# Four graph layers on one core: attention rows fetched ahead and stored in order, two kinds of pass written out without loops

**Profile.** How to read it: one execution, slowest core, us unless ns; L and a number is a source line. 1 busy time by engine, 2 the same in 40 slices (tenths; PEclk the granted TensorE clock), 3 DMA queues, 4 the chain that set the end, 5 groups by cost and what they waited for, 6 DMA issues and landing times. The chain is left out here.

```text
span 6225.2 us, 88064 instructions
## 1 busy us (share of the span) xinstructions
PE 3322.0 (53%) x20872; PEld 2526.1 (41%) x20873; DVE 3566.1 (57%) x13168; ACT 1060.5 (17%) x3183; POOL 3413.7 (55%) x4209
## 2 busy tenths in 40 slices
PE   2000210015665666266628978978966778853333
PEld 1000110004454555255524545545665677752333
DVE  8000930049996777566767347346367678864444
ACT  0000000005552111011100000000014556620000
POOL 4776467726787777277710722713704553306775
PEclk9999995558886555555558878978988899975555
DMA  7000000005664333233337648847804444411112
GB/s 302 3 3 15 13 16 14 3 13 166 195 196 125 77 78 69 42 78 76 76 41 142 167 105 157 191 100 155 195 7 116 128 124 122 114 31 52 50 50 45
DMA packets 929472, 568.06 MB, mean 91 GB/s; under 512 B 598770, under 2 KB 873436, under 8 KB 925148
## 3 DMA queue, kind: packets, MB, share of 16 engines
q1 hardware_dynamic: 811868, 351.32, 23.0%
q0 software_dynamic: 117248, 212.96, 14.2%
HBM read 384.62 MB, written 179.43 MB: 91 GB/s over the span
## 5 line engine op out<-in xcount | busy, mean ns | idle before, releaser
L256 POOL DMA_INDIRECT recordsS<-sortS_rS,sortS_addrS x416 | 439.1, 1055 | 248.9 <-issue 124.3
L849 POOL DMA_INDIRECT fild_g<-table,fild_ring x416 | 425.5, 1023 | 258.8 <-ACT fild_ring L863 133.9
L849 POOL DMA_INDIRECT gatBp_g<-table_head,gatBp_ring x416 | 416.5, 1001 | 237.0 <-issue 119.2
L849 POOL DMA_INDIRECT gatAp_g<-table_heads,gatAp_ring x416 | 427.4, 1027 | 137.4 <-issue 123.7
L256 POOL DMA_INDIRECT recordsD<-sortD_rD,sortD_addrD x392 | 401.1, 1023 | 183.3 <-issue 119.1
L913 PE MATMUL fild_ps<-fild_g,fild_oh 128*128 128x128 f32 x832 | 213.2, 438 | 393.3 <-DMA fild_g<-table,fild_ring 307.2
L824 ACT CAST pairs_blk<-pairs_p_b 128x512 f16<-128x512 f32 x512 | 284.0, 587 | 723.5 <-PE pairs_p_b L811 715.1
L809 PE MATMUL pairs_p_b<-pairs_blk,pairs_oh 128*128 128x256 f16 x1024 | 291.2, 311 | 176.0 <-DVE pairs_oh L796 172.0
L913 PEld LDWEIGHTS fild_ps<-fild_g,fild_oh 128*128 128x128 f32 x832 | 185.2, 328 | 421.1 <-DVE fild_oh L965 166.0
L155 POOL DMA_INDIRECT gcn0e_held_attr<-in_edge_attr,recD x160 | 157.5, 984 | 311.6 <-POOLq L86 263.2
L155 POOL DMA_INDIRECT gcn2e_held_attr<-in_edge_attr,indexS x160 | 157.3, 983 | 252.4 <-POOLq L86 204.0
(11 more groups left out here) (682 smaller groups left out, 10252.9 us busy)
## 6 DMA issues: line engine op xcount, KB each, us to landing
gcnw_strip<-pairs SPq DMA_DIRECT2D x150, 800.0 KB, 6.3
pairs<-pairs_blk SPq DMA_DIRECT2D x768, 64.0 KB
pairs<-sortD_blank SPq DMA_DIRECT2D x27, 1600.0 KB, 38.2
attD_g<-attrD SPq DMA_DIRECT2D x104, 256.0 KB, 4.2
attS_g<-attrS SPq DMA_DIRECT2D x104, 256.0 KB, 3.7
pairs<-pairs_blk POOLq DMA_DIRECT2D x256, 64.0 KB
attrD<-pairs_held_attr POOLq DMA_DIRECT2D x58, 256.0 KB, 2.7
gatAp_rowb<-locD SPq DMA_DIRECT2D x104, 128.0 KB, 3.0
```

The lines of the kernel that those rows point to most:

```text
L256: pool.indirect_dma_start(self.rec_dram, bass.IndirectOffsetOnAxis(ap=self.addr[:, c:c + 1], axis=0), self.r[:, c, :], None, bounds_check= ...
L849: pool.indirect_dma_start(rows(u, k), None, table, bass.IndirectOffsetOnAxis(ap=ring[:, u, k:k + 1], axis=0)).then_inc(gathered[u], 16)
```

**Old kernel.**

| | us |
|---|---|
| median of 3 runs | 6225.8 (6222.57 to 6230.85) |
| the profiled execution | 6226.78 |
| its span, from the first to the last instruction | 6225.2 |
| stage: pair counting, from its first one-hot to its last | 1414.8 to 1915.6 |
| stage: first attention's pass, first to last one-hot | 1952.8 to 2501.2 |
| stage: second attention's pass, first to last one-hot | 2618.5 to 3159.4 (first and last sum) |
| stage: attribute pass D, first to last exponential | 4712.5 to 5130.2 |
| stage: attribute pass S, first to last exponential | 5147.0 to 5499.2 |
| stage: filter's sum, first to last one-hot | 5625.8 to 6173.3 |

**Task.**

```
proj = (x @ W).reshape(N, H, F)                       # first attention: H = 8, F = 16
scores = leaky_relu(s_src[src] + s_trg[trg] + s_tp)
exp_s = exp(scores - max(scores)); att = exp_s / segment_sum(exp_s, trg)[trg]
out = segment_sum(proj[src] * att, trg)

logits = sum(two_edge * node_attr[out_idx]) / sqrt(F) # attention over edge attributes, 2 x 50000 rows
agg = segment_sum(two_edge * softmax_per_node(logits), out_idx)

agg = segment_sum(weights * x[sender], receiver)      # filter layer
```

**Change tried.** The first attention's rows are no longer gathered in its pass. A second user of the fetch (`HeadFetch`) gathers them by D's order and stores them in `head_rows`: 56 groups in the pair counting in place of the 58 attribute groups, 48 in the pass itself ahead of their use; SP then loads each group with one DMA. The attribute groups are shared out anew: none in the pair counting, 24 in the first attention's pass, 43 in each source pass, 55 in `attD`. The first attention's pass and both attribute passes are written out without loops (`one_by_one`). In the attribute passes ACT takes over the node copies from POOL, and DVE's adds are reordered. `rowb` of both attentions is fp32 (from a second stored table, `loc32`). The filter's weighted one-hot is built by four operations of 128x128 in place of two of 128x512.

```diff
-FETCH = {"pairs": 58, "source": 40, "attention": 30}
-HOLD = {"pairs": 8, "source": 6, "attention": 4}
+FETCH = {"heads": 56, "heads late": NG - 56, "gat": 24, "source": 43, "attention": 55}
+HOLD = {"heads": 8, "heads late": 4, "gat": 4, "source": 6, "attention": 4}
...
+class HeadFetch(AttrFetch):
...
+    def index(self, n, t):
+        return self.C.rec["D"][:, t, 0:1].bitcast(I32)
...
+    def wait_stored(self, eng, n):
+        k = n - self.first
+        eng.wait_ge(self.put[k % HOLD[self.kind]], 16 * (k // HOLD[self.kind] + 1))
...
             for k, (t, n) in enumerate(TR):
                 sp.dma_start(C.loc["D"][t:t + n, :], loct[0:n, k, :]).then_inc(loc_stored, 16)
-            sp.wait_ge(loc_stored, 16 * len(TR))
+                sp.dma_start(C.loc32[t:t + n, :], loct32[0:n, k, :]).then_inc(loc_stored, 16)
+            sp.wait_ge(loc_stored, 2 * 16 * len(TR))
...
             for k, (t, n) in enumerate(TR):
+                nc.vector.tensor_copy(loct32[0:n, k, :], p_tr[0:n, k, :])
                 last = nc.vector.tensor_copy(loct[0:n, k, :], p_tr[0:n, k, :])
...
-                while done < (g + 1) * FETCH["pairs"] // NG_ITEMS:
-                    attr.step(pool, done)
+                while done < (g + 1) * FETCH["heads"] // NG_ITEMS:
+                    heads.step(pool, done)
...
-                one_hot(nc, C, side, oh[:, u], i, u).then_inc(raw_ready, 1)
-                dve.wait_ge(raw_ready, nth(i, u))
-                w = weights[:, tiles(i, u)].unsqueeze(2).to_broadcast([P, G, P])
-                nc.vector.tensor_tensor(oh[:, u], oh[:, u], w, ALU.mult).then_inc(oh_ready, 1)
+                for k in range(G):
+                    t = i * (U * G) + u * G + k
+                    last = nc.vector.tensor_scalar(oh[:, u, k, :], C.iota_row[:], C.rec[side][:, bass.ds(t, 1), 1],
+                                                   weights[:, bass.ds(t, 1)], ALU.is_equal, ALU.mult)
+                last.then_inc(oh_ready, 1)
...
-        rowb = ph.sb("rowb", [P, U, GS], BF16)
+        rowb = ph.sb("rowb", [P, U, GS])
...
+        if stored:
+            heads = HeadFetch(nc, C, ph, table, "heads late")
+            attr = AttrFetch(nc, C, ph, a, "gat", FIRST["gat"])
...
+                for k in range(FETCH["heads late"]):
+                    heads.step(pool, k)
...
+                for k in range(FETCH["gat"]):
+                    attr.step(pool, k)
+                heads.all_stored(pool)
+                attr.finish(pool)
...
+                for n in range(NG):
+                    i, u = n // U, n % U
+                    if i:
+                        sp.wait_ge(oht_ready, nth(i - 1, u))
+                    keys = C.loc32[n * G:(n + 1) * G, :].rearrange("t p -> (t p)").partition_broadcast(P)
+                    sp.dma_start(rowb[:, u, :], keys).then_inc(rows_loaded[u], 16)
+                    if i:
+                        sp.wait_ge(msg_ready, nth(i - 1, u))
+                    if n >= FIRST["heads late"]:
+                        heads.wait_stored(sp, n)
+                    sp.dma_start(g[:, u], head_group(C, n)).then_inc(gathered[u], 16)
...
+def one_by_one(step):
+
+    for n in range(NG):
+        step(n // U, n % U, before=n, left=NG - 1 - n)
...
             def step(i, u, before=U, left=U):
...
+                if left >= 1:
+                    penalty(*behind(i, u, 1))
+                if before >= 3:
                     back = behind(i, u, -3)
                     nt = node_tiles(dve, C, side, *back)
                     add(*back, nt, 0)
...
-            turns(dve, step)
+            one_by_one(step)
...
+            def take_nodes(i, u):
+                nt = node_tiles(act, C, side, i, u)
+                for k in range(G):
+                    last = nc.scalar.copy(hts[:, u % 2, k, :], ht[:, bass.ds(nt[k], 1), :].squeeze(1))
+                last.then_inc(hts_ready, 1)
...
                 if left >= 1:
+                    take_nodes(*behind(i, u, 1))
                     take_rows(*behind(i, u, 1))
```

More of the change, by code:

```diff
@@ L141, in __init__, with hold, group, gather @@
     def __init__(self, nc, C, ph, a, kind, first):
+        self.hold(nc, C, ph, kind, first, F)
+        self.table = a["edge_attr_256"].rearrange("e (s f) -> (e s) f", s=2)
+    def hold(self, nc, C, ph, kind, first, width):
         self.nc, self.C, self.kind, self.first = nc, C, kind, first
[L143 to L148, removed]
+        name = kind.replace(" ", "_")
+        self.held = ph.sb(f"held_{name}", [P, HOLD[kind], G, width])
+        self.landed = [ph.sem(f"landed_{name}{q}") for q in range(HOLD[kind])]
+        self.put = [ph.sem(f"put_{name}{q}") for q in range(HOLD[kind])]
+    def index(self, n, t):
+        return self.C.rec["D"][:, t, 4:5].bitcast(I32) if n < NG else self.C.index["S"][:, t:t + 1]
+    def group(self, n):
+        return attr_group(self.C, n)
+    def gather(self, pool, k):
         n = self.first + k
-        side, slot, turn = "DS"[n // NG], k % HOLD[self.kind], k // HOLD[self.kind]
-        if turn and q == 0:
+        slot, turn = k % HOLD[self.kind], k // HOLD[self.kind]
+        if turn:
             pool.wait_ge(self.put[slot], 16 * turn)
[L153 to L156, removed]
+        for q in range(G):
+            pool.indirect_dma_start(self.held[:, slot, q, :], None, self.table,
+                                    bass.IndirectOffsetOnAxis(ap=self.index(n, n % NG * G + q), axis=0)
+                                    ).then_inc(self.landed[slot], 16)
     def store(self, eng, k):
@@ L160, in store @@
         eng.wait_ge(self.landed[slot], 16 * G * (turn + 1))
-        eng.dma_start(attr_group(self.C, self.first + k), self.held[:, slot]).then_inc(self.put[slot], 16)
+        eng.dma_start(self.group(self.first + k), self.held[:, slot]).then_inc(self.put[slot], 16)
     def step(self, pool, k):
[L164 to L169, removed]
+        self.gather(pool, k)
+        if k >= LAG:
             self.store(pool, k - LAG)
@@ L1115, in _ @@
             match_keys(0, 0)
-            turns(dve, step)
+            in_turn(dve, step)
             nt = node_tiles(dve, C, "D", NG // U - 1, U - 1)
@@ L1131, in step @@
                 nc.scalar.copy(negm[:, bass.ds(i * U + u, 1)], nm[:, u:u + 1])
+            if stored:
+                for n in range(NG):
+                    step(n // U, n % U)
+                return
             for u in range(U):
@@ L1176, in _ @@
             turn_max(0, 1)
-            turns(pe, step)
+            in_turn(pe, step)
+def one_by_one(step):
+    for n in range(NG):
+        step(n // U, n % U, before=n, left=NG - 1 - n)
 def attention_pass(nc, C, name, a, side, ht, acc, run, cont):
@@ L1211, in attention_pass @@
         block = ph.block()
[L1213 to L1219, removed]
         if side == "D":
@@ L1225, in _ @@
             def _(pool):
[L1226 to L1231, removed]
+                for k in range(FETCH["attention"]):
+                    attr.step(pool, k)
                 attr.finish(pool)
-        else:
-            @block.gpsimd
-            def _(pool):
-                turns(pool, lambda i, u, before=U, left=U: take_nodes(pool, i, u, before))
         @block.sync
@@ L1246, in load @@
                 sp.dma_start(g[:, u, :, 0:F], rows).then_inc(gathered[u], 16)
-            for u in range(U):
-                load(0, u)
-            with sp.Fori(1, NG // U) as i:
-                for u in range(U):
+            for n in range(NG):
+                i, u = n // U, n % U
+                if i:
                     sp.wait_ge(pen_ready, nth(i - 1, u))
                     sp.wait_ge(acc_done, nth(i - 1, u))
-                    load(i, u)
+                load(i, u)
         @block.vector
@@ L1313, in step @@
                     add(*back, nt, 0)
-                if left >= 1:
-                    penalty(*behind(i, u, 1))
-                if adding:
-                    add(*back, nt, 1)
-                greatest(i, u, lambda: add(*back, nt, 2) if adding else None)
-                if adding:
-                    add(*back, nt, 3)
+                    greatest(i, u, lambda s: add(*back, nt, s))
+                else:
+                    greatest(i, u, lambda s: None)
             penalty(0, 0)
-            turns(dve, step)
+            one_by_one(step)
             for u in (U - 3, U - 2, U - 1):
@@ L1351, in step @@
                     take_weights(*behind(i, u, -1), before=before - 1)
+            take_nodes(0, 0)
             take_rows(0, 0)
-            turns(act, step)
+            one_by_one(step)
             take_weights(NG // U - 1, U - 1)
```

67 lines of the change are left out of this document (46 added, 21 removed).

**Effect.** Change in run time: -3.1%.

The changed kernel takes **6033.0 us** (median of 4 runs, 6029.4 to 6034.2), the kernel before 6225.1 in the same series; the ratio is 0.969, with a 95% interval of 0.967 to 0.971. The forecast was 6051. The profiled execution of the changed kernel took 6029.4 us, its span is 6027.8.

The account below looks back on a forecast made before the run. POOL's gathers were taken to pace the first attention and filter, latencies the attribute passes. Terms 2.6 - 111 - 57 + 8 - 17 = -174 gave 6051 us against the median; range 5985 to 6170, forecast's own 5990 to 6105.

Parts of the forecast that it names:

- the 4.25 of the sum: First attention's pass: DVE sets the pace at 4.25 us a group, from 4.23 less 0.13 plus 0.15 for fp32 keys.
- The transfers' rival: First attention: transfers at 195 GB/s set the pace, 4.7 us a group, only -65 there; total 6114, chance 0.16.
- 72 x 5.97 = 430 us, against 438: First attention: POOL's 72 fetch groups take 430 us, within the 438 of the pass plus POOL's lead.
- -111: First attention's pass: 103 groups at 4.25 us in place of 5.32, a change of -111 us, range -80 to -125.
- -57: Attribute pass D: 103 groups at 3.50 us, 361 us for 418, a change of -57 us.
- the turns' stall: Attribute pass D: DVE stands 6.9 us at each loop turn of eight groups, gone 11 times when written out.
- The chain of latencies: Attribute passes: dependent steps across engines take an estimated 7.0 us over two groups, the same as ACT's 3.50 a group.
- ACT's rival: Attribute passes: ACT's copies don't overlap and register loads add time, 4.1 us a group; D +5, S +70; total 6175, chance 0.13.
- ACT's idle time gone: Sign for both attribute passes: exponentials every 3.5 us, with ACT's 1.05 us of idle time a group used up.
- +8: Attribute pass S: 3.50 us a group from 3.42, 361 us for 352, +8 us, range -12 to +39.
- the mean of 982 from the pair counting: Filter's sum: POOL's 416 gathers fall from 1023 to the pair counting's 982 ns, -17 us, range 0 to -33.
- The slower rival: All three written-out passes: instruction streams stop as at the loop's turn, 269 us on top; total 6321, chance 0.06.

Follow-up runs that it names:

- the first combined kernel: Changed kernel with the old order of adds, 20 and 59 attribute groups (first attention, pass D), and pair-counting fetches over its first 244 items: 5956.9 us, ratio 0.957.

**Why the prediction held.**

The forecast's mechanism is the one that came; its sizes were a little small, and in three stages the total came closer than its terms. Its own range, 5990 to 6105, is not the sum of the ends that it names (6001 to 6130); the measured 6033 lies in both.

- *First attention.* DVE sets the pace as said. A group takes 4.06 us (one reduction to the next) for the 4.25 of the sum: the fp32 comparison costs 0.13 us (479 ns against 352), close to the 0.15 taken (the bounds given for it, +0.07 and +0.39, don't follow from the 45 ns that they start from), and straight-line code took 0.30 off a group (4.35 in a loop), not 0.13. That is not the whole of the gaps: DVE is still idle 18 of 400 us, 0.18 a group, where it was idle 39 of 430 in the loop, and its operations follow one another more closely. The transfers' rival fell: 218 GB/s at a share of 0.75, no wait.
- *POOL's cover there failed.* The step "72 x 5.97 = 430 us, against 438" is the wrong one: POOL's gathers took 1065 ns beside a DVE that hardly pauses, and its work from first gather to last store 446 us; DVE was done after 434. At the forecast's 4.25 us a group DVE would have ended some 21 us later, behind POOL's last store. So -119 beside -111 is in part luck: DVE gained 25 us more than forecast, and 17 of it went to the wait. Fewer fetches gave 15 of these back.
- *Attribute pass D.* -57 was near -62, and the turns' stall was its largest term: 69 us (417.7 to 348.7 with the loop moved), 6.3 a turn. But the reason given, that code has loops, is not the one: the stall goes by where the loop lies, and comes with the loading of its instructions. The rest is two terms of opposite sign: straight-line code, with the copies on ACT and the new shares of the fetch, gained another 14 us (348.7 to 334.8, both with the old adds), and the new order of adds took 21 of it back (355.7).
- *Both attribute passes.* Two estimates gave 3.50. The chain of latencies was right: 3.46 with the two adds in it, 3.24 without. ACT's was wrong, since its copies were priced by exponentials (1.18 for 0.80), and that it gave the same number is luck. So ACT's rival had no ground, and the sign "ACT's idle time gone" did not come: ACT waited 36 us in D and 41 in S for DVE's last step. S's +5 is the adds' price of 24 us (333.1 to 356.9) less the 19 that straight-line code gained, and so near +8 by luck.
- *Filter.* Right mechanism, size off: the mean of 982 from the pair counting was the wrong neighbour, 951 was measured. The Trainium skill ("SBUF — State Buffer", section "SBUF: two separate sides") would have had POOL's gathers held back by one-source fp32 operations in SBUF too, where they run in a two-port mode. Beside the filter's four of them the gathers take 951 ns, near their median of 944, and beside the bf16 comparison 1123 in place of 1067. For the fp32 form the measurement speaks against the rule, if this form, with its two pointer operands, runs in such a mode, which no row shows; the bf16 one agrees with it.
- *The slower rival*, code that is not there, did not appear in straight-line code: once under way, DVE's longest "issue" is 0.3 us in the first attention's pass and 2.1 in D, where such waits sum to 25 us over 104 groups. By the instruction packets it is, though, what stalls the loop.

The second source pass is 6 us longer in the changed kernel, 3 with fewer fetches and 1 in the first combined kernel. In the changed kernel PE waits some 4 us for the last strip of pairs there; what makes that load late stays open. So does what of the +1.7 us at the start of the first attention's pass is new code, and what the rest.

**What to carry to other kernels.**

Before a loop is written out because its turn stalls, move it by some hundred instructions and see whether the stall, and with it the packets on the instruction queues, goes away: the move alone was worth 69 us in pass D here. What writing out brings beyond that is smaller and has to be measured by itself (31 us in the first attention's pass, 19 in S with the old adds, 1 with the new). Work that is taken off a critical engine's path still has an end: line up the end of each helper queue with the stage it hides in, from the gathers' duration beside the busy engine and not beside an idle one. And an add is only free ahead of a wait if nothing that others wait for stands behind it.

**What was not expected of the hardware.**

The same loop stalls 6 to 8 us a turn or not at all, by how many instructions stand ahead of it in DVE's program: pass D 417.7 and 348.7 us in the kernel before, 448.2 and 358.8 in the changed one, with 110 more; the second attention's turns 54.0 and 3.6 us of "issue" with a shorter pass ahead. Where it stalls, instructions are loaded in every round (49 packets more in D, 57 against 7 in the second attention). The Trainium skill ("Runtime: NRT & Kernel Launch", section "Instruction fetch mechanics") says that instructions are fetched ahead in sequence, page by page, and that a taken branch out of the window held stalls; the pages of 256 instructions in an expectation above are its figure. The runs agree: the loop stalls where it loads instructions anew, and its place decides whether it does. At which places that happens they don't show, since S stood the move and no other shift was tried.
